# Interference stage and head of a recommendation tower: another order of rotations, unit vectors, roots and top-layer products

### What does this kernel compute?

```python
# er/ei: encoders 2048 -> 2048 -> 4 states x 512; then complex attention over the 4 states
R = einsum('bnd,ned->bne', attn_r, int_Wr) - einsum('bnd,ned->bne', attn_i, int_Wi)
I = einsum('bnd,ned->bne', attn_r, int_Wi) + einsum('bnd,ned->bne', attn_i, int_Wr)
phase = arctan2(Ii * Rj - Ri * Ij, Ri * Rj + Ii * Ij)
f = cos(phase) * strength[..., None]
sup_r, sup_i = einsum('bijd,bjd->bd', f, R), einsum('bijd,bjd->bd', f, I)
norm = sqrt(sum(sup_r ** 2 + sup_i ** 2, axis=-1, keepdims=True) + 1e-08)
mr = (sup_r @ meas_Mr.T - sup_i @ meas_Mi.T) / norm
mi = (sup_r @ meas_Mi.T + sup_i @ meas_Mr.T) / norm
amp = sqrt(mr ** 2 + mi ** 2)
z = gelu(layernorm(amp @ post_W.T + post_b) * post_g + post_be)
h = maximum(concat([z, r_x]) @ W_top1 + b_top1, 0)     # 512 + 2048 features -> 512
y = maximum(h @ W_top2 + b_top2, 0) @ W_top3
```

### Which lines change?

- ScalarE loads the table of the reciprocal root by a small instruction of its own ahead of `split_attended(1)`. Tile `int` 5 is split after the first rotation is taken and its inverse begun; on VectorE it follows unit vector 0.
- Splits and takes are in a written-out order. Unit vectors 4 and 5 are made as one pair. The four weights of half 0 are applied by one instruction.
- `keep_features(0)` moves from ahead of `begin_weights(1, 2)` and the last inverse to behind both.
- The roots of the amplitudes are taken one half after the other, each right behind its square.
- TensorE does `top_x(0)` ahead of the first measurement instead of `top_x(0, 1, 2)`, and the others are placed anew. In the last product with `z_out`, the features `k` are the outer loop, and each waits for its own `z_out`.
- The input and `top_x` 0 are loaded first of the head's tiles.

```diff
-HEAD = {("meas", 0): (2, 0), ("meas", 1): (2, 1), ("top_x", 0): (3, 0), ("top_x", 1): (3, 1), ("top_x", 2): (4, 0),
-        ("top_x", 3): (4, 1), ("x", 0): (6, 0), ("post", 0): (5, 0), ("top_z", 0): (5, 1), ("top2", 0): (6, 1)}
+HEAD = {("x", 0): (2, 0), ("top_x", 0): (2, 1), ("meas", 0): (3, 0), ("meas", 1): (3, 1), ("top_x", 1): (4, 0),
+        ("top_x", 2): (4, 1), ("top_x", 3): (5, 0), ("post", 0): (5, 1), ("top_z", 0): (6, 0), ("top2", 0): (6, 1)}
...
                 split(at("int", 4))
+
+                act.wait_ge(spare_set, 1)
+                act.activation(spare[:, 0:1], spare[:, 1:2], ACT.Abs_reciprocal_sqrt).then_inc(spare_set, 1)
                 split_attended(1)
                 act.wait_ge(a_lo_done, 2 * DK)
                 negate(0)
                 negate(1)
+                negate(2)
+                take(0)
+                negate(3)
+                inverse(0)
                 split(at("int", 5))
-                negate(2)
-                negate(3)
-
-                for t in range(INT):
-                    take(t)
-                    if t == NT + 2:
-                        begin_weights(1, 1)
-                    if t == INT - 1:
-                        keep_features(0)
-                        begin_weights(1, 2)
-                    inverse(t)
-                    if t + RING < INT:
-                        split(at("int", t + RING))
-                    if t == 1:
-                        begin_weights(0, 1)
-                    if t == NT - 1:
-                        begin_weights(0, 2)
-                    if t == NT:
-                        begin_weights(0, NT - 1)
+                take(1)
+                inverse(1)
+                split(at("int", 6))
+                take(2)
+                begin_weights(0, 1)
+                inverse(2)
+                split(at("int", 7))
+                take(3)
+                begin_weights(0, 2)
+                inverse(3)
+                take(4)
+                begin_weights(0, 3)
+                take(5)
+                inverse(4, 2)
+                take(6)
+                begin_weights(1, 1)
+                inverse(6)
+                take(7)
+                begin_weights(1, 2)
+                inverse(7)
+                keep_features(0)
                 begin_weights(1, NT - 1)
...
-                for b in range(2):
                     act.wait_ge(amp_step, 2 * b + 2)
                     act.activation(amp[:, 2 * b:2 * b + 2, :], meas_sq[:, b, 0, :, :], ACT.Sqrt).then_inc(amp_done, 1)
...
+                def apply_all(c):
+
+                    dve.wait_ge(weighted, len(LATER_TERMS) * (c + 1))
+                    dve.tensor_tensor(z[:, c, :, :, :], z[:, c, :, :, :],
+                                      weight[c][:, :, :].unsqueeze(2).broadcast_to([P, NT, 2, HALF]),
+                                      ALU.mult).then_inc(applied[c], NT)
...
                 split_attended(1)
-                split(at("int", 5))
 
                 dve.wait_ge(strength_set, 3)
                 everything = range(NT)
                 add_squares(0)
                 unit_vector(0)
-                split(at("int", RING))
+                split(at("int", 5))
                 add_squares(1)
                 unit_vector(1)
                 compare(0, 1)
-                split(at("int", RING + 1))
+                split(at("int", 6))
                 add_squares(2)
                 unit_vector(2)
+                compare(0, 2)
+                split(at("int", 7))
                 add_squares(3)
-                compare(0, 2)
                 weigh(0, 2, *everything)
                 unit_vector(3)
-                add_squares(4)
                 compare(0, 3)
-                add_squares(5)
                 weigh(0, 3, *everything)
-                for n in range(NT):
-                    apply(0, n)
-                unit_vector(4)
-                unit_vector(5)
+                add_squares(4, 2)
+                apply_all(0)
+                unit_vector(4, 2)
                 compare(1, 1)
...
                 for n in range(NT):
                     sum_states(0, n)
+                top_x(0)
                 for i in range(2):
                     pe.wait_ge(head_in["meas", i], 16)
-                top_x(0, 1, 2)
                 measure(0, 0)
                 measure(0, 1)
                 pe.wait_ge(ones_set, 1)
                 sum_squares(0)
-                top_x(3, 4, 5, 6)
+                top_x(1, 2, 3, 4, 5, 6, 7)
                 for n in range(NT):
                     if n == NT - 1:
-                        top_x(7)
+                        top_x(8)
                     sum_states(1, n)
-                top_x(8)
+                top_x(9)
...
-                top_x(9, 10)
                 pe.wait_ge(head_in["post", 0], 16)
                 for k in range(DK):
                     pe.wait_ge(amp_done, k // 2 + 1)
                     last = pe.matmul(ps[:, B_POST, :], amp[:, k, :], head_w["post", 0][:, k * D:(k + 1) * D], start=False,
                                      stop=k == DK - 1)
+                    if k == 1:
+                        top_x(10)
                 last.then_inc(posted, 1)
-                top_x(11, 12, 13)
+                top_x(11, 12, 13, 14)
                 pe.wait_ge(normed, 3)
                 for k in range(DK):
                     last = pe.transpose(ps[:, B_Z, k * P:(k + 1) * P], post_n[:, k * P:(k + 1) * P], ident[:, :])
                 last.then_inc(z_turned, 1)
-                top_x(14, 15)
+                top_x(15)
                 pe.wait_ge(head_in["top_z", 0], 16)
-                pe.wait_ge(z_done, DK)
-                for mt in range(DK):
-                    for k in range(DK):
+                for k in range(DK):
+                    pe.wait_ge(z_done, k + 1)
+                    for mt in range(DK):
```

More of the change, by code:

```diff
@@ L451, in take, with inverse @@
                     act.activation(z[:, c, n, :, :], both, ACT.Copy).then_inc(free, 1)
-                def inverse(t):
+                def inverse(t, m=1):
                     c, n = divmod(t, NT)
[L455 to L458, removed]
+                    act.wait_ge(sq_sum, t + m)
+                    act.activation(unit[:, c, n:n + m, 0, :], mag[:, c, n:n + m, :],
+                                   ACT.Abs_reciprocal_sqrt).then_inc(rough, m)
+                    act.wait_ge(rough, 2 * t + m)
+                    act.activation(unit[:, c, n:n + m, 1, :], unit[:, c, n:n + m, 0, :], ACT.Square).then_inc(rough, m)
                 def begin_weights(c, n):
@@ L551, in _ @@
                 negate(1)
+                negate(2)
+                take(0)
+                negate(3)
+                inverse(0)
                 split(at("int", 5))
-                negate(2)
-                negate(3)
-                for t in range(INT):
-                    take(t)
-                    if t == NT + 2:
-                        begin_weights(1, 1)
-                    if t == INT - 1:
-                        keep_features(0)
-                        begin_weights(1, 2)
-                    inverse(t)
-                    if t + RING < INT:
-                        split(at("int", t + RING))
-                    if t == 1:
-                        begin_weights(0, 1)
-                    if t == NT - 1:
-                        begin_weights(0, 2)
-                    if t == NT:
-                        begin_weights(0, NT - 1)
+                take(1)
[19 more added lines that the diff above has]
+                keep_features(0)
                 begin_weights(1, NT - 1)
-                act.wait_ge(spare_set, 1)
+                act.wait_ge(spare_set, 2)
                 act.activation(spare[:, 0:1], spare[:, 1:2], ACT.Sqrt).then_inc(spare_set, 1)
@@ L586, in _ @@
                 act.activation(dev[:, 2:3], dev[:, 2:3], ACT.Sqrt).then_inc(std_done, 1)
-                act.wait_ge(spare_set, 2)
+                act.wait_ge(spare_set, 3)
                 act.activation(spare[:, 0:1], spare[:, 1:2], ACT.Gelu).then_inc(spare_set, 1)
@@ L695, in split_attended, with add_squares @@
                             op0=ALU.add, op1=ALU.subtract).then_inc(a_lo_done, 1)
-                def add_squares(t):
+                def add_squares(t, m=1):
                     c, n = divmod(t, NT)
[L699 to L703, removed]
+                    dve.wait_ge(squares, t + m)
+                    dve.tensor_tensor(mag[:, c, n:n + m, :], unit[:, c, n:n + m, 0, :], unit[:, c, n:n + m, 1, :],
+                                      ALU.add).then_inc(sq_sum, m)
@@ L705, in unit_vector @@
+                def unit_vector(t, m=1):
                     c, n = divmod(t, NT)
[L706 to L710, removed]
-                    if t >= 2:
-                        dve.wait_ge(units, t - 1)
@@ L714, in unit_vector @@
[L714 to L719, removed]
+                    some = slice(n, n + m)
@@ new lines, in unit_vector @@
```

(17 more changed lines are left out.)

### What did one profiled run look like?

One profiled execution on the slowest core, in us unless ns is written; L12 is line 12 of the kernel. 1 busy time (PEld: TensorE's weight loads), 2 busy tenths in 40 slices (PEclk: granted clock), 3 DMA queues, 4 the chain that ended last, 5 costly groups with the idle time before them and its releaser, 6 DMA issues.

```text
span 413.5 us, 5286 instructions; the slowest of 8 cores (410.3 to 413.5 us)
## 1 busy us (share of the span) xinstructions
PE 389.7 (94%) x2217; PEld 318.4 (77%) x2217; DVE 289.8 (70%) x280; ACT 269.5 (65%) x294; POOL 16.7 (4%) x21
## 2 busy tenths in 40 slices
PE   2889899899998999999999999999999999989997
PEld 1566577677786777877888887888878999989987
DVE  2587678769977699697567984367798368889330
ACT  4564665999659996778756974664784676433123
POOL 3003400000000000000000000030000000000000
DMA  7999999999999999997599720502202549791000
GB/s 216 331 351 323 327 345 342 330 347 331 341 331 342 342 334 334 345 341 268 181 324 349 265 103 2 185 22 101 104 0 101 199 171 311 236 284 74 0 2 0
DMA packets 14665, 95.50 MB, mean 231 GB/s; under 512 B 1767, under 2 KB 1800, under 8 KB 3496
## 3 DMA queue, kind: packets, MB, share of 16 engines
q1 hardware_dynamic: 14354, 94.90, 68.1%
q0 software_dynamic: 288, 0.27, 0.4%
HBM read 95.08 MB, written 0.08 MB: 230 GB/s over the span
## 4 chain that ended last, share of the span: by engine, by line
PE 48%; ACT 17%; DVE 15%; DMA 15%; issue 2%; SPq 1%; DVEq 0%; ACTq 0%
DMA raw<-w_stream 15%; ACT w_hi L348 8%; PE ps L970 7%; PE ps L965 6%; PE ps L967 6%; DVE w_lo L609 5%; PE ps L929 5%; PE ps L930 4%; PE ps L931 4%; ACT h L373 3%; PE ps L923 2%; PE ps L924 2%; PE ps L925 2%; DVE dot L732 2%; PE ps L1146 2%
## 5 line engine op out<-in xcount | busy, mean ns | idle before, releaser
L609 DVE TENSOR_TENSOR w_lo<-raw,w_hi 128x2048 fp32r<-128x2048 f32 x79 | 180.1, 2290 | 60.0 <-ACT w_hi L348 59.8
L348 ACT ACTIVATE w_hi<-raw 128x2048 fp32r<-128x2048 f32 x79 | 151.8, 1927 | 61.8 <-DMA raw<-w_stream 61.6
L970 PE MATMUL ps<-w_lo,x_hi 128*128 128x512 f32 x124 | 35.8, 410 | 5.1 <-DVE w_lo L609 5.1
L970 PE MATMUL ps<-w_lo,h_hi 128*128 128x512 f32 x128 | 35.4, 398 | 2.8 <-DVE w_lo L609 2.5
L965 PE MATMUL ps<-w_hi,x_hi 128*128 128x512 f32 x124 | 34.3, 398 | 3.0 <-ACT w_hi L348 3.0
L965 PE MATMUL ps<-w_hi,h_hi 128*128 128x512 f32 x128 | 34.7, 393 | 0.0
L970 PEld LDWEIGHTS ps<-w_lo,x_hi 128*128 128x128 f32 x124 | 21.5, 188 | 17.0 <-DVE w_lo L609 13.7
L967 PE MATMUL ps<-w_hi,h_lo 128*128 128x512 f32 x128 | 34.3, 389 | 0.0
L967 PE MATMUL ps<-w_hi,x_lo 128*128 128x512 f32 x124 | 33.2, 389 | 0.0
L970 PEld LDWEIGHTS ps<-w_lo,h_hi 128*128 128x128 f32 x128 | 23.2, 188 | 10.9 <-DVE w_lo L609 6.7
L965 PEld LDWEIGHTS ps<-w_hi,x_hi 128*128 128x128 f32 x124 | 22.4, 188 | 10.5 <-ACT w_hi L348 4.6
(11 more groups left out here) (171 smaller groups left out, 619.2 us busy)
## 6 DMA issues: line engine op xcount, KB each, us to landing
raw<-w_stream SPq DMA_DIRECT2D x79, 1024.0 KB, 11.4
head_top_x<-w_stream SPq DMA_DIRECT2D x4, 1024.0 KB, 9.9
head_meas<-w_stream SPq DMA_DIRECT2D x2, 1024.0 KB, 9.3
x_raw<-xT SPq DMA_DIRECT2D x4, 256.0 KB, 11.3
raw<-w_stream SPq DMA_DIRECT2D x4, 256.0 KB, 6.6
head_x<-xT SPq DMA_DIRECT2D x1, 1024.0 KB, 8.1
head_post<-w_stream SPq DMA_DIRECT2D x1, 1024.0 KB, 11.1
head_top_z<-w_stream SPq DMA_DIRECT2D x1, 1024.0 KB, 13.8
```

The source lines that it names most:

```text
L348: act.activation(w_hi[:, s % RING, :], raw[:, s % RING, :], ACT.Identity).then_inc(hi_done, 1)
L609: dve.tensor_tensor(w_lo[:, s % RING, :], raw[:, s % RING, :], w_hi[:, s % RING, :].bitcast(F32), ALU.subtract).then_inc(lo_done, 1)
L970: last = pe.matmul(ps[:, base + j, :], hi[:, k, :], wl[:, j * BANK:(j + 1) * BANK], start=False, stop=False)
```

### What were the times without the change?

| what | before |
|---|---|
| time, median of 3 runs | 417.19 us (416.53 to 419.74) |
| profiled execution, its own time | 415.44 us |
| its span, slowest core | 413.5 us (cores 410.3 to 413.5) |
| granted TensorE clock | 1.000 on this core |
| PE, DVE, ACT busy | 389.7, 289.8, 269.5 us |
| 371 to 385 us: PE, DVE, ACT busy | 13.87, 13.45, 3.71 us of 14.00 |
| 385 to 394.5 us: PE, DVE, ACT busy | 9.47, 1.95, 1.96 us of 9.50 |

### Did it help?

Run time went up by 0.96%.

The changed kernel takes 421.37 us (median of 7 runs, 420.06 to 422.03) where the kernel before took 417.19 us. The ratio is 1.0096, with a 95% interval of 1.008 to 1.0112: about 4 us slower.

What follows compares the result with a forecast made beforehand. The prediction took TensorE to bound the kernel from the rotations onward: a 3.4 us gap less 1.3 gave +2.1 us, then 417.2 + 2.0 = 419.2 us with about 0.1 changed at the second layer's first wait; range 415.4 to 421.2 us.

Steps and rivals of the forecast that it cites:

- TensorE sets the end, VectorE's shorter chain gives little: From the rotations onward: TensorE bounds the time; VectorE's chain, with compare(1, 2) 3.8 us earlier, can hand back only little.
- VectorE gains because unit vector 0 no longer waits 2.17 us through a table load, and a later wait of 1.21 us goes: VectorE's chain: both waits vanish, the second ahead of the weights, so compare(1, 2) ends near 369.3 instead of 373.1.
- The copy comes later and opens a gap: Ahead of the first measurement: ScalarE's feature copy moves behind weights and last inverse; TensorE idles 3.4 us instead of 1.1.
- 369.3 + 0.6 + 0.9 + 0.5: Working from the end of compare(1, 2) to when the first measurement could start, given as 371.2 instead of 370.81.
- The sum, +2.1 us: "From there it is busy throughout": From the first measurement on: TensorE never idles, so the change costs 3.4 - 1.3 = +2.1 us.
- 1.3 us taken off for the old gap: The amount subtracted from the new 3.4 us gap ahead of the first measurement in the predicted sum.
- Roots one by one, the new places of top-layer products and the outer loop over features only fill waits that are already full: After the first measurement: later interleaving of roots, statistics and top layer gains nothing; second layer's first wait changes about 0.1.
- The way to the other side, a copy by about 369 us: Strongest counter-case: faster paired units bring ScalarE's copy early, TensorE's gap shrinks; with tail cuts 415.5 us; no separate chance.

### Why was the prediction right in direction, and which term it lacked?

The main cause of the measured outcome: the feature copy of half 0 stands behind a wait of ScalarE that it has nothing to do with, TensorE idles 3.2 us in front of the first measurement, and behind that gap it runs the measurement partly at half clock. With the copy alone put back early, the kernel's ratio fell from 1.0096 to 0.9974, by 5.1 us.

- *TensorE sets the end, VectorE's shorter chain gives little.* Right. On the profiled cores VectorE's `compare(1, 2)` came 4.2 us earlier against the rotations (3.8 were forecast), yet the kernel is slower. VectorE has the last states ready at 384.07 us and TensorE reads them from 390.34 us.
- *VectorE gains because unit vector 0 no longer waits 2.17 us through a table load, and a later wait of 1.21 us goes.* The size of the gain was met, its way was not. The 1.21 us went, but unit vector 0 still waited 1.79 us, and from it to the end of `compare(1, 2)` the chain took 40.14 us in place of 39.59. The gain lies ahead of that vector: ScalarE's first take of a rotation began 5.79 us behind TensorE's first rotation matmul and not 10.22, as it no longer stands behind the split of tile 5 and its wait of 2.07 us for the load, and the vector followed the take 0.4 us sooner. This is read from the traces, and no run made that move alone. That 3.8 is near 4.2 is luck in part.
- *The copy comes later and opens a gap.* Right in place and size: 3.4 us forecast, 3.17 to 3.19 us measured on all cores, where the profiled core before had 1.12 us for another reason (the re-loaded input; two other cores waited 1.09 and 0.67 us for it, the other five at most 0.15). The working has small slips: 369.3 + 0.6 + 0.9 + 0.5 is 371.3 and not 371.2. Putting the same move alone into the kernel before cost 5.3 us.
- *The sum, +2.1 us: "From there it is busy throughout".* This is the step that failed. (Its 1.3 us taken off for the old gap is the 1.1 of the sentence before; no row shows 1.3, and with 1.1 the sum is +2.3. The first stage measured +1.98.) It is true that TensorE is busy throughout, but busy at half clock for a part: a gap was priced at its length, and the term for what comes behind it was missing. From the measurement's start to the next instruction took 8.84 us on the profiled core (granted clock 0.62 in its first 4.55 us) in place of 7.15, and up to 10.15 us on others: 1.7 to 3.0 us on top of the gap. So the forecast of 419.2 us, against 421.37 measured, had the direction and half of the size, and the outcome stands at the very end of the stated range: that ended at 421.2 us, 417.19 times the ratio is 421.19, and the median is 421.37. The clock goes with the gap, not with the lateness: with two top-layer products (1.8 us) moved into the gap, the measurement started as late as in the changed kernel, the gap was 1.4 us, the clock stayed at 1.00 and 3.4 us came back.
- *Roots one by one, the new places of top-layer products and the outer loop over features only fill waits that are already full.* Right: with the old tail in the changed kernel the ratio was 1.0102, with the new one 1.0096. From the second measurement to the last small layer the changed kernel takes 0.19 us more than before for the same work (0.1 had been allowed), and with the old tail it takes as much: 15.87 us either way.
- *The way to the other side, a copy by about 369 us.* It named the right lever, but not the way to it: no faster pair of unit vectors frees ScalarE from its wait, and the place in the queue does. With the copy in front the time was 1.1 us (0.26%) under the kernel before. From the sums to the last small layer every core then takes 44.46 or 44.47 us; before, the three cores that waited 0.67 to 1.12 us for the input took 45.92 to 45.97 and the others 44.55 to 45.39. So most of that gain is likely the input loaded earlier, but this is read from the traces and was not run by itself.

### What carries over to other kernels?

In an in-order queue an instruction also pays for the waits of those in front of it: put the instruction that feeds the busiest engine ahead of any wait that it doesn't need, even when its own work is short. When work is moved away from the front of TensorE's stage, look for the gap that it had filled; here 1.8 us of independent products in the right place were worth 3.4 us. And price a gap of TensorE of some microseconds by its length and by what the granted clock shows in the stretch behind it, as busy shares there stay at 100%.

### What did the runs show of the hardware?

TensorE's clock ahead of and in the first measurement: behind gaps of 3.17 to 5.21 us (the changed kernel with either tail, and the kernel before with the late copy), every core lost time to the lower clock: the 64 records of the measurement took 8.71 to 10.31 us. Behind gaps of 1.12 and 1.38 to 1.44 us none did, with 7.31 and 7.38 us. The loss didn't grow with the gap: at 5.21 us it took 9.30 us (core 3 of the old kernel with the late copy), at 3.18 us it took 10.31 us (core 6 of the changed kernel). Part of the lower clock can fall into the gap itself, where no matmul runs: on that core 3 the 5.38 us up to the measurement had 0.74 granted. Nor did the clock fall at the same moment: in the changed kernel core 7 had 0.88 granted within the gap already, core 2 1.00 throughout the gap and 0.62 behind it. No run put a gap between 1.44 and 3.17 us at this place, so what such a gap costs is open.
